# Turning the first half of a graph network's state with DMA transposes instead of TensorE transposes

### What does this kernel compute?

```python
for _ in range(5):                                  # N_STEPS, N = 2048 nodes, state 2048 x 256
    s_in = state @ in_W.T + in_b
    s_out = state @ out_W.T + out_b
    a_in = Af @ s_in                                # Af is the 2048 x 2048 adjacency matrix
    a_out = Af.T @ s_out
    a = jnp.concatenate([a_in, a_out, state], axis=-1)
    r = jax.nn.sigmoid(a @ r_W.T + r_b)
    z = jax.nn.sigmoid(a @ z_W.T + z_b)
    joined = jnp.concatenate([a_in, a_out, r * state], axis=-1)
    h_hat = jnp.tanh(joined @ h_W.T + h_b)
    state = (1.0 - z) * state + z * h_hat
out = jnp.tanh(state @ o1_W.T + o1_b) @ o2_W.T + o2_b
```

### What does the change do?

The first half's turn by TensorE goes away (16 fp32 transposes in each of steps 0 to 3). In its place the sums S1 to S4 of the first half are formed on the untransposed state (`form_early`), each of the seven pieces is split as it lies into a high and a low fp16 part in one of four staging slots (`stage`, `stage_low`), and SyncE issues eight DMA transposes of 128 x 128 fp16 for each piece, 56 in a step, that write the parts to `Lp` (`move`). The staging slots lie where `s_reset` and `zt` lie, so in chunk 2 `split_rs` waits for pieces 4 and 5, and the first z gate for piece 6. Beside this the gate sums of chunks 1 and 3 take their terms in another order, a few waits and the order of two bias terms in the startup change, and `first_layer_hidden(0)` moves by two places in the last chunk.

```diff
+MOVED = [L11, L12, S2, S1, S3, S4, L22]
+MOVED0 = [S2, S3, S4, L11, L12, S1, L22]
+READ_BY = {L11: "P1", L12: "P2", S2: "P6", S1: "P5", S3: "P7", S4: "P3", L22: "P4"}
+MOVES = 8 * 16
 
-BASES = [(0, L11), (0, L12), (0, L22), (0, L21), (1, L12), (1, L22), (1, L11), (1, L21)]
+BASES = [(1, L12), (1, L22), (1, L11), (1, L21)]
...
+        def staged(i, part):
+            first = 14336 + 1024 * (i % 4) + 512 * part
+            return work[:, first:first + 512].rearrange("p (e m) -> p e m", e=2)
...
+            def move(t, i):
+                piece = moved_order(t)[i]
+                sp.wait_ge(stage_split, NT * t + i + 1)
+                if t >= 1:
+                    sp.wait_ge(done[READ_BY[piece]], set_no(t, 1, 1) + 1)
+                elif piece in (S2, S3, S4):
+
+                    sp.wait_ge(wc_split, 3)
+                    sp.wait_ge(deg_top_spread, 1)
+                else:
+                    sp.wait_ge(sum0_done, 15 if piece in (L11, L12) else 16)
+                for part in (HI, LO):
+                    for k in range(4):
+                        e, b = divmod(k, 2)
+                        first = 14336 + 1024 * (i % 4) + 512 * part + P * k
+                        sp.dma_start_transpose(out=Lp[:, part, piece, 2 * b + e, :],
+                                               in_=work[:, first:first + P]).then_inc(moved[i], 16)
+
+            for t in range(STEPS - 1):
+                for i in range(NT):
+                    move(t, i)
...
+                if q == Z and K % CHUNKS == 2 and K // CHUNKS < STEPS - 1:
+
+                    act.wait_ge(moved[6 if m == 0 else 3], MOVES * (K // CHUNKS + 1))
...
+                if K % CHUNKS == 2 and K // CHUNKS < STEPS - 1:
+
+                    act.wait_ge(moved[4], MOVES * (K // CHUNKS + 1))
                 nc.scalar.activation(s_reset[:, HI, f, :], gate_bank(K % CHUNKS, f), ACT.Copy,
                                      scale=k_scale[:, 0:1]).then_inc(rs_hi, 1)
 
+            def stage(t, i):
+
+                piece = moved_order(t)[i]
+                if i >= 4:
+                    act.wait_ge(moved[i - 4], MOVES * (t + 1))
+                else:
+                    act.wait_ge(gate_summed, G * (CHUNKS * t + 2))
+                act.wait_ge(state_new, FT * (CHUNKS * t + 2))
+                if piece in COMBS:
+                    act.wait_ge(early_formed, 4 * t + COMBS.index(piece) + 1)
+                nc.scalar.activation(staged(i, HI), staged_source(t, i), ACT.Copy,
+                                     scale=STATE_SCALE).then_inc(stage_hi, 1)
...
             def split_rs(K, f):
                 dve.wait_ge(rs_hi, FT * K + f + 1)
+                if K % CHUNKS == 2 and K // CHUNKS < STEPS - 1:
+
+                    dve.wait_ge(moved[5], MOVES * (K // CHUNKS + 1))
...
+            def stage_low(t, i):
+                dve.wait_ge(stage_hi, NT * t + i + 1)
+                nc.vector.scalar_tensor_tensor(staged(i, LO), staged_source(t, i), STATE_SCALE, staged(i, HI),
+                                               ALU.mult, ALU.subtract).then_inc(stage_split, 1)
...
                 for d in range(2):
+                    stages = d == 1 and t < STEPS - 1
                     keep_p1(t, 1, d)
                     split_uv(t, 1, d, C11)
                     keep_u2(t, 1, d)
-                    if d == 1 and t < STEPS - 1:
-                        split_left(t, 0)
-                        split_left(t, 1)
+                    if stages:
+                        stage(t, 4)
                     keep_p5(t, 1, d)
+                    if stages:
+                        stage(t, 5)
                     keep_u3(t, 1, d)
+                    if stages:
+                        stage(t, 6)
...
-                    if t == 0 and (pos, n) == (2, 0):
-                        for i in range(4):
-                            turn_left(t, i)
...
                 for d in range(2):
                     product(t, 1, d, "P1", ALL)
                     product(t, 1, d, "P2", ALL)
-                    if d == 1 and t < STEPS - 1:
-                        turn_left(t, 0)
-                        turn_left(t, 1)
-                    product(t, 1, d, "P6", ALL)
-                    if d == 1 and t < STEPS - 1:
-                        turn_left(t, 2)
-                        turn_left(t, 3)
-                    for kind in ("P5", "P7", "P3", "P4"):
+                    for kind in ("P6", "P5", "P7", "P3", "P4"):
                         product(t, 1, d, kind, ALL)
```

More of the change, by code:

```diff
@@ L54 @@
 RZ_BANKS = [(6, 7), (4, 5)]
-BASES = [(0, L11), (0, L12), (0, L22), (0, L21), (1, L12), (1, L22), (1, L11), (1, L21)]
-BASE_BANKS = [0, 1, 2, 4, 3, 0, 4, 5]
+MOVED = [L11, L12, S2, S1, S3, S4, L22]
[3 more added lines that the diff above has]
+BASES = [(1, L12), (1, L22), (1, L11), (1, L21)]
+BASE_BANKS = [3, 0, 4, 5]
 NB = len(BASES)
-LEFTS = [(0, L11), (0, L12), (0, L22), (0, S1), (0, S2), (0, S3), (0, S4),
-         (1, L12), (1, L22), (1, L11), (1, S1), (1, S2), (1, S3), (1, S4)]
+COPIES = [0, 1, 3]
+NC = len(COPIES)
+LEFTS = [(1, L12), (1, L22), (1, L11), (1, S1), (1, S2), (1, S3), (1, S4)]
 NT = len(LEFTS)
@@ L64 @@
 COMBS = [S1, S2, S3, S4]
+EARLY_SLOT = {S1: 6, S2: 7, S3: 3, S4: 6}
 GROUPS0 = [(p, d, q, f) for d in range(2) for p in range(2) for q in ((0, 1) if d == 0 else (1, 0))
@@ L282, in gnn_kernel @@
         state_new = sem("state_new")
+        early_formed = sem("early_formed")
+        stage_hi = sem("stage_hi")
+        stage_split = sem("stage_split")
+        moved = [sem(f"moved{i}") for i in range(NT)]
         base_copied = sem("base_copied")
@@ L362, in left_source, with moved_order, by_tiles, block_tiles @@
             return src.rearrange("p (t n) -> p t n", n=P)
+        def moved_order(t):
+            return MOVED0 if t == 0 else MOVED
+        def by_tiles(src):
+            return src.rearrange("p (m e) -> p e m", e=2)
+        def block_tiles(piece):
+            c = 0 if piece in (L11, L21) else 2
+            f = 1 if piece in (L21, L22) else 0
+            return by_tiles(state_t[:, f, chunk_of(c)])
+        def early_comb(t, piece):
+            src = scratch[:, COMB_SLOT[piece], :] if t == 0 else \
+                uv[:, EARLY_SLOT[piece], :, :].rearrange("p h n -> p (h n)").bitcast(F32)
+            return src.rearrange("p (e m) -> p e m", e=2)
+        def staged(i, part):
+            first = 14336 + 1024 * (i % 4) + 512 * part
+            return work[:, first:first + 512].rearrange("p (e m) -> p e m", e=2)
+        def staged_source(t, i):
+            piece = moved_order(t)[i]
+            return early_comb(t, piece) if piece in COMBS else block_tiles(piece)
         FIRST_LEFT = [(0, 0, L11), (1, 0, L21), (0, 1, L12), (1, 1, L22)]
@@ L468, in _ @@
             first_norm(9)
-            pool.wait_ge(c_ready, 3)
+            pool.wait_ge(wc_parked, 3)
             for i in range(TILES):
@@ L562, in park_sum @@
                 act.wait_ge(own_w_turned, 3)
-                act.wait_ge(c_ready, 3)
+                act.wait_ge(c_ready, 1 if g < 3 else 2 if g == 3 else 3)
                 nc.scalar.activation(early_sum(g), bank[GROUP0_BANKS[g]], ACT.Copy).then_inc(sum0_parked, 1)
@@ L644, in split_rs @@
                     act.wait_ge(gate_summed, G * K)
+                if K % CHUNKS == 2 and K // CHUNKS < STEPS - 1:
+                    act.wait_ge(moved[4], MOVES * (K // CHUNKS + 1))
                 nc.scalar.activation(s_reset[:, HI, f, :], gate_bank(K % CHUNKS, f), ACT.Copy,
                                      scale=k_scale[:, 0:1]).then_inc(rs_hi, 1)
+            def stage(t, i):
+                piece = moved_order(t)[i]
+                if i >= 4:
[7 more added lines that the diff above has]
+                                     scale=STATE_SCALE).then_inc(stage_hi, 1)
             def copy_base(t, i):
                 h, piece = BASES[i]
+                slot = {L21: 3, L22: 0, L12: 2}[piece]
                 act.wait_ge(turned, NB * t + i + 1)
-                if i == 3:
-                    if t >= 1:
-                        act.wait_ge(c22_added, set_no(t, 1, 1) + 1)
-                else:
-                    act.wait_ge(left_split, NT * t + 7)
-                slot = {L21: 3, L22: 0, L12: 2}[piece]
+                if t == 0:
+                    act.wait_ge(stage_split, NT)
+                elif slot == 3:
+                    act.wait_ge(c22_added, set_no(t, 1, 1) + 1)
+                else:
+                    act.wait_ge(uv_split[C11 if slot == 0 else C22], set_no(t, 1, 1) + 1)
                 nc.scalar.activation(scratch[:, slot, :], bank[BASE_BANKS[i]], ACT.Copy).then_inc(base_copied, 1)
@@ L662, in split_left @@
                 if piece in COMBS:
-                    act.wait_ge(comb_dve, 8 * t + 4 * h + COMBS.index(piece) + 1)
+                    act.wait_ge(comb_dve, 4 * t + COMBS.index(piece) + 1)
                 else:
                     act.wait_ge(turned, NB * t + BASES.index((h, piece)) + 1)
```

(223 more changed lines are left out.)

18 lines of the change are left out of this document (2 added, 16 removed).

### What does the profiler show before the change?

The page is one execution under the profiler, slowest core; times in us unless marked ns, Lnnn a source line. Parts: engine busy times, 40 slices in busy tenths (PEclk is TensorE's granted clock), DMA queues, the critical chain, the costliest instruction groups (busy, mean ns, idle before and its releaser), DMA issues.

```text
span 1093.0 us, 13215 instructions
## 1 busy us (share of the span) xinstructions
PE 1068.6 (98%) x5431; PEld 526.5 (48%) x5431; DVE 661.1 (60%) x997; ACT 381.9 (35%) x576; POOL 105.7 (10%) x107
## 2 busy tenths in 40 slices
PE   7699999999999999999999999999999999999997
PEld 6454444444444444444444454444444444444475
DVE  6978977687467228724732863473287337426677
ACT  4867323134233223322322333232243322223344
POOL 1128090000030000000000000000000000400000
PEclk9899999999999999999999999999999999999998
DMA  9840000000000000000000000000000030000002
GB/s 341 318 151 1 1 1 1 1 1 1 1 1 1 1 1 1 1 1 1 1 1 1 1 1 1 1 1 1 1 1 1 1 116 5 1 1 1 1 1 78
DMA packets 9676, 28.24 MB, mean 26 GB/s; under 512 B 777, under 2 KB 4753, under 8 KB 7569
## 3 DMA queue, kind: packets, MB, share of 16 engines
q1 hardware_dynamic: 9616, 27.40, 6.9%
HBM read 25.30 MB, written 2.10 MB: 25 GB/s over the span
## 4 chain that ended last, share of the span: by engine, by line
PE 85%; DVE 10%; ACT 2%; SPq 1%; DMA 1%; issue 1%; DVEq 0%; ACTq 0%
PE psum L1710 39%; PE psum L1692 35%; PE psum L1603 6%; PE psum L1786 1%; DMA work<-adj_dram 1%; DVE psum L1191 1%; ACT Xv L878 1%; DVE psum L1190 1%; PE psum L1944 1%; SPq L378 1%; PE psum L1825 0%; DVE Xu L1000 0%; DVE work L1149 0%; ACT Xv L498 0%; PE psum L1589 0%
## 5 line engine op out<-in xcount | busy, mean ns | idle before, releaser
L1710 PE MATMUL psum<-work,W 128*128 128x512 f16 x2160 | 469.5, 379 | 1.3 <-DVE work L1180 1.3
L1710 PEld LDWEIGHTS psum<-work,W 128*128 128x128 f16 x2160 | 211.2, 98 | 255.2 <-ACT psum L638 1.7
L1692 PE MATMUL psum<-Xv,Lp 128*128 128x512 fp8e4 x896 | 197.0, 379 | 0.0
L1692 PE MATMUL psum<-Xu,Lp 128*128 128x512 fp8e4 x896 | 196.6, 379 | 0.0
L1692 PEld LDWEIGHTS psum<-Xu,Lp 128*128 128x128 f16 x896 | 87.6, 98 | 104.9
L1692 PEld LDWEIGHTS psum<-Xv,Lp 128*128 128x128 f16 x896 | 87.9, 98 | 103.4
L638 ACT ACTIVATE psum<-psum,biases,inv 128x512 f32<-128x512 f32 x80 | 60.0, 750 | 208.4 <-DVE psum L1191 208.4
L1174 DVE SCALAR_TENSOR_TENSOR work<-work,u_scale 128x512 f16<-128x512 f32 x48 | 36.4, 759 | 130.4 <-ACT work L615 130.4
L1190 DVE SCALAR_TENSOR_TENSOR psum<-work,c_gate,psum 128x512 f32<-128x512 f16 x120 | 89.9, 749 | 22.1 <-PE psum L1710 21.1
L1191 DVE SCALAR_TENSOR_TENSOR psum<-work,c_gate,psum 128x512 f32<-128x512 f16 x120 | 90.7, 756 | 4.3
L463 POOL TENSOR_TENSOR work<-work 128x512 f32<-128x512 f32 x16 | 20.8, 1301 | 705.9 <-ACT work L584 705.9
(11 more groups left out here) (177 smaller groups left out, 893.0 us busy)
## 6 DMA issues: line engine op xcount, KB each, us to landing
work<-adj_dram SPq DMA_DIRECT2D x16, 1024.0 KB, 7.5
Xv<-x_dram SPq DMA_DIRECT2D x8, 256.0 KB, 7.4
Xv<-x_dram SPq DMA_DIRECT2D x4, 512.0 KB, 8.2
out_dram<-Xv SPq DMA_DIRECT2D x8, 256.0 KB, 2.0
Xu<-L_gnn_r_W_dram SPq DMA_DIRECT2D x1, 768.0 KB, 6.8
Xu<-L_gnn_z_W_dram SPq DMA_DIRECT2D x1, 768.0 KB, 8.2
Xu<-L_gnn_h_W_dram SPq DMA_DIRECT2D x1, 768.0 KB, 9.7
Xu<-L_gnn_o_W_dram SPq DMA_DIRECT2D x2, 256.0 KB, 3.4
```

The lines of the kernel that those rows point to most:

```text
L1692: last = mm(bank[SET_BANKS[d][b]], Lp[:, part, piece, i, :], moving(d, p, right, i), start=(fresh and i == 0 and part == HI), stop=(i == H ...
L1710: last = mm(b, W16[:, wp, q, k, m * P:(m + 1) * P], src, start=(first and i == 0 and j == 0), stop=(final and i == len(kts) - 1 and j == 2))
```

### How long did it take before?

| what | value |
| --- | --- |
| time, median of 3 | 1096.09 us (1095.76 to 1097.82) |
| profiled execution | 1094.79 us |
| its span | 1093.0 us |
| TensorE (PE) busy | 1068.6 us, 98% |
| VectorE (DVE) busy | 661.1 us, 60% |
| ScalarE (ACT) busy | 381.9 us, 35% |
| chain that ended last | PE 85%, DVE 10%, ACT 2% |
| granted TensorE clock, mean | 0.992 |
| DMA after the loads, before the heads' loads | 1 GB/s |

### What happened to the run time?

Slower: a run takes 12.7% more time than it did.

| kernel | median, us | ratio to the kernel before, 95% interval |
| --- | --- | --- |
| before, beside it | 1095.92 (1094.74 to 1097.82) | 1 |
| changed | 1234.08 (1231.84 to 1236.99) | 1.1265 (1.1242 to 1.1289) |

The account below looks back on a forecast made before the run. TensorE was taken to bound the kernel where the change acts: 1096.1 us less 7.6 us for transposes removed, with new stages, reorderings and hidden DMA transposes at nothing, gives 1088.5 us, range 1085 to 1160 us.

Parts of the forecast that it names:

- TensorE bounds the stretch, and the transposes taken from it are worth 1.9 us a step: At a step's end TensorE runs without gap; removing two groups of eight transposes, 0.95 us each, saves 7.6 us over four steps.
- The new stages and the other reorderings cost nothing: Sums and splits on ScalarE and VectorE move to a stretch where both have idle time; these and other reorderings: nothing.
- The points at which the transfers may start and must be done: Start after P1 of the last set, 576.3 us; pieces 0 to 5 needed at 605.93, piece 6 at 613.38.
- The price of one transpose, "under 0.75 us": Each of 56 DMA transposes a step costs under 0.75 us, as one queue's transfers overlap; held somewhat likelier than not.
- this way to the other side: Transposes pass the queue singly at 1.0 us, 56 against 35 us a step; near 1170 us; slower by over 0.2%: 0.42.
- About 0.75 us each can still be hidden: TensorE needs the split only after four gates, 15.5 us behind 598.91, so about 0.75 us a transfer stays hidden.

### Why was the prediction wrong?

**The main cause.** The change issues 56 DMA transposes in each of four steps, and SyncE is occupied 1.23 us by each, whatever its width: a step's stream takes 71.7 us, and the kernel can hide about 34. The rest stands in TensorE's path: in one step 30.0 us of idle time, all but 2.2 us of it behind the transfers, and some 8 us more for matmuls at a lower clock behind the pauses. With the same 56 transfers as plain copies (0.60 us each on SyncE) the kernel took 1100.2 us, and with the same data in 14 wider transposes (1.26 us each) 1088.1 us, against 1234.1 us for the change and 1095.9 us before it. What in a transpose instruction takes SyncE 1.23 us stays open.

**TensorE bounds the stretch, and the transposes taken from it are worth 1.9 us a step: right.** With 14 transposes of 128x512 a step, whose stream is hidden, a step takes 192.2 us, and 193.7 us in the kernel before: 1.5 us less. A new wait of TensorE for ScalarE, 0.27 us in the first set behind chunk 1, takes part of the difference.

**The new stages and the other reorderings cost nothing: nearly right.** In the kernel with 14 transposes a gap of 2.2 us stands in step 1's first set behind chunk 1, where ScalarE makes the new splits ahead of the copy that TensorE waits for. The start gives something back: a gap of 1.27 us between chunks 0 and 1 is gone, and TensorE reaches chunk 0 at 130.7 to 133.1 us in the profiled executions of the changed kernel and its variants, and at 133.5 us in the one of the kernel before. That this comes from the reordered start was not tried by itself.

**The points at which the transfers may start and must be done: right as far as named, but one kind was left out.** In step 1 of the changed kernel they start when the first product of the last set ends (420.16 us), and among the instructions that wait for them are the split of r times the state and the first z gate. The prediction allowed 35 us up to the z gate, which is 0.6 us for each of 56. It did not name the staging itself: with four slots for seven pieces, ScalarE must wait for the transfers of pieces 0 to 2 before it stages pieces 4 to 6, and it waited 91.3 us there over the four steps. This held the copies and splits that TensorE needs, so that TensorE stood still for 5.43 us inside the last set and for 6.66 us ahead of chunk 2, 12.1 of the 30.0 us. With plain copies, whose stream is half as long, the same line still waited 19.6 us and TensorE stood in no last set. More slots were not tried.

**The price of one transpose, "under 0.75 us": the step that failed.** It was taken as somewhat likelier because transfers of one queue overlap. They do overlap: each transpose lands 2.4 us after its issue, and a new one starts every 1.28 us. But the issue itself is serial, and its 1.23 us, not the landing, sets the rate. The first one of the stream in step 1, on an idle queue, already takes 1.10 us. The profile of the kernel before holds no transpose to read a price from. The prediction named this way to the other side and priced it too low, at 1.0 us and 1170 us. With the measured stream its own sum gives 71.7 us less 35 us, four times, less 7.6 us, so 139 us more: 1235 us, where 1234.1 was measured. Part of that closeness is luck, as the sum has neither the lower clock nor the wait of the staging. The Trainium skill ("VectorE: DVE Perf Modes", "The three transpose paths") has 1309 ns for a DMA transpose of 128x128. The trace agrees for that size (1275 ns from start to start), and a step's stream of 71.7 us is near the 73 us that the prediction worked out from it. Wider ones cost no more: 128x512 in one instruction occupied SyncE 1257 ns.

**"About 0.75 us each can still be hidden": wrong too.** This was some 36 us for the first 48 transfers, and looked at the h gates alone, the first matmuls behind the split. With 0.66 us a transfer (56 plain copies, a stream of 37.0 us) the kernel was already 0.5% slower than before, and with a stream of 40.4 us (28 transposes of 128x128 and 7 plain copies) 1.9% slower. Between the kernel with 14 transposes (1088.1 us) and that with plain copies (1100.2 us) lie 3 us a step, so about 34 of their 37 us were hidden, an estimate from these two. The difference is 6.4 us in the first step and some 2 us in each of the next two (194.2 and 194.4 us with plain copies, 192.2 us with 14 transposes). The first step has less room: chunk 2 starts there 18.1 us behind the stream's start (188.05 to 206.15 us), and 20.5 us behind it in step 2 (581.41 to 601.89 us). What runs out first in step 2 is not the h gates but what stands behind the split on its engine. The split on VectorE waits 5.53 us for a transfer, and with it all that VectorE and ScalarE do in chunk 2 comes late, the first z gate too, which itself waits for no transfer. TensorE then waits 0.68 us for the state's split for the next chunk, and 1.04 us for the state that the next turn reads.

**Between 40 and 72 us next to nothing is hidden.** From the kernel with 28 transposes of 128x128 and 7 plain copies to the change the stream grows by 31.3 us a step, 125 us in four, and the time by 119 us.

### What carries over to other kernels?

Ask of a transfer how long its issue holds the engine that issues it, when it lands, and what it moves. Here the burst of small ones went at the first price, so count instructions before bytes, and make each as wide as its layout allows: a transpose four times as wide cost the issuing engine 1.26 us in place of 1.23. The layout can forbid it: the form of 128x512 put two blocks in each other's place, and the widest form that had every block in its place, 28 of 128x256 a step, took 1100.5 us, still 0.5% more than the kernel that turns on TensorE. Where buffers are reused, work out the window from the last reader of the old data to the first waiter for the new, count the staging slots as such buffers too, and follow each waiter's engine in order to all that stands behind it, not only to the next matmul.

### What did the runs show of the hardware?

- A DMA transpose of fp16 from SBUF to SBUF occupied SyncE for 1.23 us at 128x128, 1.25 us at 128x256 and 1.26 us at 128x512 (medians), a plain copy of 128x128 fp16 for 0.60 us. I had expected the price to go with the size or to be near that of a plain transfer.
- Landing behind the issue was 2.4 us for 128x128 and 128x256 and 2.5 us for 128x512, and 1.8 us for the plain copy of 128x128.
- With pauses of 5.4, 6.7 and 11.1 us TensorE's granted clock was 0.81 over a stretch of 49 us, and 0.50 in the 4 us behind the second of them. In that step matmuls at the lower clock took some 8 us more, beside the 30 us of idle time.
